# Scales copied in DRAM and loaded ahead of the stores, first low parts on VectorE, order of the last units changed, in a gated feed-forward kernel

**Profile.** How to read it: one execution, slowest core, us unless ns; L and a number is a source line. 1 busy time by engine, 2 the same in 40 slices (tenths; PEclk the granted TensorE clock), 3 DMA queues, 4 the chain that set the end, 5 groups by cost and what they waited for, 6 DMA issues and landing times.

```text
span 845.7 us, 9583 instructions
## 1 busy us (share of the span) xinstructions
PE 767.0 (91%) x3248; PEld 620.2 (73%) x3248; DVE 553.7 (65%) x705; ACT 422.1 (50%) x734; POOL 95.5 (11%) x81
## 2 busy tenths in 40 slices
PE   6379887878889999999999999998999999999997
PEld 5268665766668787777778887787878886888875
DVE  5665547646556567766677679575866769666575
ACT  3856234535534526375665726565755544343441
POOL 2441132232221202000000002000000002000000
PEclk9789999999899999999999999999999999999999
DMA  9714675775765659666551678565650786665552
GB/s 304 275 47 138 210 232 155 232 215 173 212 175 164 211 187 396 202 208 224 175 174 50 235 242 319 200 203 197 208 188 27 258 304 239 210 184 177 199 172 100
DMA packets 92144, 169.55 MB, mean 200 GB/s; under 512 B 8768, under 2 KB 25280, under 8 KB 91456
## 3 DMA queue, kind: packets, MB, share of 16 engines
q1 hardware_dynamic: 91808, 168.86, 60.8%
q10 hardware_dynamic: 288, 0.08, 0.0%
HBM read 129.05 MB, written 39.85 MB: 200 GB/s over the span
## 4 chain that ended last, share of the span: by engine, by line
PE 58%; DVE 14%; DMA 12%; ACT 8%; issue 5%; SPq 3%; DVEq 0%; ACTq 0%
PE ps L1073 19%; PE ps L1074 19%; PE ps L1075 19%; DMA scale<-in_scales 12%; ACT xt L364 4%; DVE x_lo L891 3%; DVE made L758 2%; DVE whole L749 2%; SPq L264 1%; DVE x_sum L795 1%; DVE x2p_lo L766 1%; ACT xm_hi L376 1%; SPq L258 1%; DVE xt L720 1%; DVE res L781 1%
## 5 line engine op out<-in xcount | busy, mean ns | idle before, releaser
L1073 PE MATMUL ps<-x_hi,ring 128*128 128x512 f32 x672 | 266.4, 396 | 18.6 <-ACT ps L481 10.2
L1074 PE MATMUL ps<-x_lo,ring 128*128 128x512 f32 x672 | 264.2, 393 | 0.0
L1075 PE MATMUL ps<-x_hi,ring 128*128 128x512 f32 x672 | 264.0, 393 | 0.0
L1073 PEld LDWEIGHTS ps<-x_hi,ring 128*128 128x128 f32 x672 | 127.6, 190 | 54.2 <-ACT ps L481 14.2
L1075 PEld LDWEIGHTS ps<-x_hi,ring 128*128 128x128 f32 x672 | 127.7, 190 | 26.9
L1074 PEld LDWEIGHTS ps<-x_lo,ring 128*128 128x128 f32 x672 | 127.7, 190 | 25.9
L364 ACT ACTIVATE xt<-xt,gated,gate_n 128x64 f32<-128x64 f32 x224 | 76.7, 428 | 104.5 <-DVE gated L714 104.5
L891 DVE TENSOR_TENSOR x_lo<-x_sum,x_hi 128x512 fp32r<-128x512 f32 (+1 forms) x96 | 82.8, 883 | 12.6 <-ACT x_hi L497 8.6
L473 ACT ACTIVATE f<-ps,bias 128x512 f32<-128x512 f32 x96 | 64.7, 690 | 41.2 <-PE ps L1075 41.2
L851 DVE TENSOR_TENSOR res<-ps,res 128x512 f32<-128x512 f32 x72 | 48.5, 688 | 30.7 <-PE ps L1075 30.7
L822 DVE TENSOR_TENSOR ps<-s,ps 128x512 f32<-128x512 f32 x48 | 33.3, 693 | 52.4 <-PE ps L1075 48.0
(11 more groups left out here) (79 smaller groups left out, 1049.9 us busy)
## 6 DMA issues: line engine op xcount, KB each, us to landing
ring<-made_w SPq DMA_DIRECT2D x336, 256.0 KB, 3.8
made_w<-made SPq DMA_DIRECT2D x16, 1280.0 KB, 5.9
xt<-in_x SPq DMA_DIRECT2D x32, 256.0 KB, 5.4
code<-in_codes SPq DMA_DIRECT2D x16, 512.0 KB, 7.6
scale<-in_scales SPq DMA_DIRECT2D x32, 256.0 KB, 8.2
res<-in_x SPq DMA_DIRECT2D x4, 2048.0 KB, 9.8
made_w<-plain SPq DMA_DIRECT2D x64, 128.0 KB, 6.1
out<-res SPq DMA_DIRECT2D x12, 512.0 KB, 5.7
```

What stands on the lines that cost most here:

```text
L1073: pe.matmul(dest, w_hi, a_hi, start=start, stop=False, skip_group_check=True)
L1074: pe.matmul(dest, w_hi, a_lo, start=False, stop=False, skip_group_check=True)
L1075: return pe.matmul(dest, w_lo, a_hi, start=False, stop=stop, skip_group_check=True)
```

**Starting point.**

- time, median of 3 runs: 848.18 us (842.65 to 849.38)
- profiled execution: 847.49 us, span 845.7 us
- granted TensorE clock, mean: 0.968
- TensorE (PE) busy: 767.0 us, 91%
- VectorE (DVE) busy: 553.7 us, 65%
- ScalarE (ACT) busy: 422.1 us, 50%
- GpSimd (POOL) busy: 95.5 us, 11%
- DMA: 169.55 MB, mean 200 GB/s

**Computes.**

```python
gate = relu(cond @ W3 + b3)                                   # 64 x 512
v    = (64 * x + x.sum(axis=1, keepdims=True)) * gate[:, None, :]
x1   = relu(v @ W2 + b2)
w_up   = ((w_up_q - 7.5) * repeat(w_up_scale, 64, axis=1)).T
w_down = ((w_down_q - 7.5) * repeat(w_down_scale, 64, axis=1)).T
x2   = relu(x1 @ w_up + b_up + x1 @ w_up_lora_a @ w_up_lora_b)
y    = x2 @ w_down + b_down + x2 @ w_down_lora_a @ w_down_lora_b
out  = x + y
```

**Patch.** The scales are copied once, eight times each, into a DRAM tensor `made_s`, and one transfer per unit loads from there (before: two broadcast transfers from the input). There are three scale buffers instead of two; scales of unit u+4 and codes of unit u+3 are issued ahead of the stores of unit u instead of behind them. In VectorE's list `dequantize(u + 2)` moves behind the first two tiles of unit u; TensorE's `low_rank(u + 2)` moves between the second and third tile of unit u. The low parts of `w2` and of the low-rank tables go from GpSimd to VectorE; the tables use three groups of 32 rows instead of four, and the low part of the wide one is made in two pieces. At the start, five of the eight modulations of `x` are on VectorE (before four) and three on ScalarE. The residual fix in blocks 1 to 3 goes from GpSimd (two operations on half of `res`) to VectorE, tile by tile. Modulations for the next block come one per unit, not two at a time. In the last block unit U7 comes ahead of both D2 units, the last two `x2` pairs lie where `x1` was, and their steps are spread anew. The diff, cut:

```diff
-            ("U", 5), ("U", 6), ("D", 2, 0), ("U", 7), ("D", 2, 1), ("D", 3, 0), ("D", 3, 1)]
+            ("U", 5), ("U", 6), ("U", 7), ("D", 2, 0), ("D", 2, 1), ("D", 3, 0), ("D", 3, 1)]
+
+
+    ON_DVE, ON_ACT = (0, 1, 2, 3, 5), (4, 6, 7)
+
+    def gate_no(s, t):
+        return ON_ACT.index(t) + 1 if s == 0 else len(ON_ACT) + 8 * (s - 1) + t + 1
...
+    MODULATED = [3, 4, 6, 7, 8, 10, 11, 12]
+
+
+    def x2_set(s, p):
+        return p % 2 + (2 if s == SBS - 1 and p >= NP - 2 else 0)
...
+        x2_place = [("x2", 0), ("x2", 28672), ("x1", 0), ("x1", 28672)]
+        x2_hi = [sb(f"x2_hi{v}", [P, 7, T], F32R, over, skip) for v, (over, skip) in enumerate(x2_place)]
+        x2_lo = [sb(f"x2_lo{v}", [P, 7, T], F32R, over, skip + 14336) for v, (over, skip) in enumerate(x2_place)]
+        x2_sum = [sb(f"x2_sum{v}", [P, 7, T], F32, over, skip + 14336) for v, (over, skip) in enumerate(x2_place)]
...
-        scale = [sb(f"scale{v}", [P, 1024], F32, "x2", 40960 + 4096 * v) for v in range(2)]
+        scale = [sb(f"scale{v}", [P, 1024], F32, "x2", 40960 + 4096 * v) for v in range(2)] + [sb("scale2", [P, 1024], F32, "s4")]
...
+        COPIES = 8
+        made_s = nc.dram_tensor("made_s", [UNITS, 2, COPIES, 1024], F32, kind="Internal").ap()
...
             def load_scale(u):
-                if u >= 2:
-                    sp.wait_ge(dequantized, u - 2 + 1)
-                for h in range(2):
-                    sp.dma_start(scale[u % 2][64 * h:64 * h + 64, :],
-                                 scales[uid(FIRST[u]), h:h + 1, :].to_broadcast([64, 1024])).then_inc(scale_loaded[u % 2], 16)
+                if u >= 3:
+                    sp.wait_ge(dequantized, u - 3 + 1)
+                rows = made_s[uid(FIRST[u])].rearrange("h c v -> (h c) v").unsqueeze(1)
+                sp.dma_start(scale[u % 3][:], rows.to_broadcast([2 * COPIES, P // 2 // COPIES, 1024])).then_inc(scale_loaded[u % 3], 16)
...
+                if k == 1:
+                    sp.dma_start(made_s, scales.unsqueeze(2).to_broadcast([UNITS, 2, COPIES, 1024])).then_inc(scales_copied, 16)
             sp.dma_start(raw_tables[:], tables[:]).then_inc(tables_loaded, 16)
+            load_x(0, KD)
+            load_x(0, KD + 1)
             load_codes(0)
+            sp.wait_ge(scales_copied, 16)
             load_scale(0)
-            for k in range(KD):
-                load_x(0, KD + k)
-            load_codes(1)
-            load_scale(1)
-            load_codes(2)
+            load_x(0, KD + 2)
+            load_x(0, KD + 3)
+            for u in (1, 2):
+                load_codes(u)
+                load_scale(u)
             sp.wait_ge(w2_split, KD)
             for k in range(KD):
                 sp.dma_start(made_w2[k], w2_in_ring[k][:].rearrange("p h v -> p (h v)").bitcast(F32)).then_inc(w2_stored, 16)
-            sp.wait_ge(tab_split, 3)
-            load_res(0)
+            load_scale(3)
             for u in range(UNITS):
-                if u + 2 < UNITS:
-                    load_scale(u + 2)
+                if u + 4 < UNITS:
+                    load_scale(u + 4)
+                if u + 3 < UNITS:
+                    load_codes(u + 3)
+                if u == 0:
+                    sp.wait_ge(tab_split, 3)
+                    load_res(0)
                 store_plain(u)
                 if 2 <= u < 10:
                     load_x(1, u - 2)
                 store_made(u)
...
-                if u + 3 < UNITS:
-                    load_codes(u + 3)
...
-                    if s < SBS - 1 and 3 <= n < 11:
-                        load_x(s + 1, n - 3)
+                    if s < SBS - 1 and n < 8:
+                        load_x(s + 1, n)
...
         def _(pool):
-            for k in range(KD):
-                pool.wait_ge(w2_cast, k + 1)
-                pool.tensor_tensor(w2_in_ring[k][:, 1, :], raw_w2[:, k, :], w2_in_ring[k][:, 0, :].bitcast(F32),
-                                   ALU.subtract).then_inc(w2_split, 1)
-
-            pool.wait_ge(tab_cast, 2)
-            flat, raw = lora[:].rearrange("p v d -> p (v d)"), raw_tables[:, 0:2 * D]
-            pool.wait_ge(w2_split, KD)
-            for n, q in enumerate((1, 3)):
-                rows = slice(q * QUAD, (q + 1) * QUAD)
-                pool.tensor_tensor(flat[rows, :], raw[rows, :], flat[rows, :].bitcast(F32), ALU.subtract).then_inc(tab_split, 1)
-                pool.wait_ge(tab_split, n + 1)
-            flat, raw = wide[:].rearrange("p h c -> p (h c)"), raw_tables[:, 2 * D:2 * D + NH * P]
-            pool.tensor_tensor(flat[2 * QUAD:P, :], raw[2 * QUAD:P, :], flat[2 * QUAD:P, :].bitcast(F32),
-                               ALU.subtract).then_inc(tab_split, 1)
-            pool.wait_ge(tab_split, 3)
-
...
-            for s in range(1, SBS):
-                pool.wait_ge(res_loaded, 16 * s + 16)
-                pool.tensor_tensor(res[:, 2:4, 1, :], res[:, 2:4, 1, :], res[:, 0:2, 1, :], ALU.subtract).then_inc(res_fixed, 1)
-                pool.wait_ge(res_fixed, 2 * s - 1)
-                pool.tensor_tensor(res[:, 2:4, 1, :], res[:, 2:4, 1, :], res[:, 2:4, 0, :], ALU.add).then_inc(res_fixed, 1)
-
         @block.vector
         def _(dve):
+            def w2_low(k):
+                dve.wait_ge(w2_cast, k + 1)
+                dve.tensor_tensor(w2_in_ring[k][:, 1, :], raw_w2[:, k, :], w2_in_ring[k][:, 0, :].bitcast(F32),
+                                  ALU.subtract).then_inc(w2_split, 1)
+
+
+            def lora_low():
+                rows, flat = slice(2 * QUAD, 3 * QUAD), lora[:].rearrange("p v d -> p (v d)")
+                dve.wait_ge(tab_cast, 1)
+                dve.tensor_tensor(flat[rows, :], raw_tables[rows, 0:2 * D], flat[rows, :].bitcast(F32), ALU.subtract).then_inc(tab_split, 1)
+
+            def wide_low(part, casts):
+                rows = slice(QUAD, 2 * QUAD)
+                dve.wait_ge(tab_cast, casts)
+                dve.tensor_tensor(wide_flat[rows, part], raw_wide[rows, part], wide_flat[rows, part].bitcast(F32),
+                                  ALU.subtract).then_inc(tab_split, 1)
...
             def dequantize(u):
                 dve.wait_ge(code_loaded[u % 3], 16 * (u // 3) + 16)
-                dve.wait_ge(scale_loaded[u % 2], 32 * (u // 2) + 32)
-                dve.scalar_tensor_tensor(out=whole[u % 3][:], in0=code[u % 3][:], scalar=-ZERO_POINT, in1=scale[u % 2][:],
+                dve.wait_ge(scale_loaded[u % 3], 16 * (u // 3) + 16)
+                dve.scalar_tensor_tensor(out=whole[u % 3][:], in0=code[u % 3][:], scalar=-ZERO_POINT, in1=scale[u % 3][:],
...
+            def fix_c22(s, dd):
+
+                to = res[:, dd + 2, 1, :]
+                dve.wait_ge(res_loaded, 16 * s + 16)
+                dve.tensor_tensor(to, to, res[:, dd, 1, :], ALU.subtract).then_inc(res_fixed, 1)
+                dve.wait_ge(res_fixed, 4 * (s - 1) + 2 * dd + 1)
+                dve.tensor_tensor(to, to, res[:, dd + 2, 0, :], ALU.add).then_inc(res_fixed, 1)
...
+            x_sum(0, 0)
+            x_shift(0)
+            x_modulate(0)
+            w2_low(0)
+            x_sum(0, 1)
+            x_shift(1)
+            x_low(0, 0)
+            x_modulate(1)
+            w2_low(1)
+            x_sum(0, 2)
+            x_shift(2)
+            x_low(0, 1)
+            x_modulate(2)
+            w2_low(2)
+            x_sum(0, 3)
+            x_shift(3)
+            x_low(0, 2)
+            x_modulate(3)
+            w2_low(3)
+            x_sum(0, 4)
+            x_gate(0, 4)
+            x_low(0, 3)
+            lora_low()
+            wide_low(slice(0, T), 2)
+            x_sum(0, 5)
+            x_shift(5)
+            x_modulate(5)
+            x_sum(0, 6)
+            x_gate(0, 6)
+            x_sum(0, 7)
+            x_gate(0, 7)
+            dequantize(0)
+            x_low(0, 4)
+            add_lora(0)
+            x_low(0, 5)
+            x1p_low(0, 0)
+            x1p_low(0, 2)
+            x_low(0, 6)
+            dequantize(1)
+            x_low(0, 7)
+            plain_low(0)
             dve.wait_ge(bias_loaded, 16)
             dve.scalar_tensor_tensor(out=b_c22, in0=b_down[:, 2:4], scalar=2.0, in1=b_down[:, 0:2], op0=ALU.mult,
                                      op1=ALU.subtract).then_inc(bias_done, 1)
-            for k in range(KD):
-                x_sum(0, KD + k)
-                x_gate(0, KD + k)
-                if k > 0:
-                    x_low(0, KD + k - 1)
-            dequantize(0)
-            x_low(0, 2 * KD - 1)
-            dequantize(1)
-            x1p_low(0, 0)
-            x1p_low(0, 2)
-            add_lora(0)
-            plain_low(0)
+            wide_low(slice(T, NH * P), 3)
+            add_lora(1)
...
                 if u < 14:
                     plain_low(u + 1)
-                    if u + 2 < UNITS:
-                        dequantize(u + 2)
                 evacuate(u, 0)
-                if u + 2 < UNITS:
-                    add_lora(u + 2)
                 evacuate(u, 1)
```

(159 more changed lines are left out.)

88 lines of the change are left out of this document (43 added, 45 removed).

**Predicted.** The prediction took the first block to be bound by a loop through the scale transfers, not by an engine. Gains of 35, 7, 2 and 2 us, 46 in sum, less 2 us of new waits, gave 848 - 44 = 804 us, range 786 to 828.

**Outcome.** New time over old: 0.9029, so faster.

The changed kernel takes 764.92 us (median of 4 runs, 764.35 to 765.55) against 848.46 us before: ratio 0.9029, 95% interval 0.8987 to 0.907, faster by 83.5 us. The forecast was 804 us, between 786 and 828 us: right in direction, but the gain was nearly twice the 44 us forecast.

The account below looks back on a forecast made before the run.

Parts of the forecast that it names:

- what bounded the first block: First block: a loop through one scale transfer per unit, 8.1 us of 15.4 us; TensorE and the transfers stand next.
- the first block, 35 us forecast: First block: breaking the loop saves 3.2 us per unit over some 11 units, 35 us.
- 12.2 us per unit: First block: reckoned time per unit once the loop breaks, 3.2 us less than 15.4 us.
- a transfer share of 0.70 over 15.4 us: First block: transfers take 10.8 us of every unit, close to full, beside TensorE's 11.2 us.
- the forecast's own 11 units: First block: the number of units, some 11, over which 3.2 us each was to be saved.
- the start, 7 us forecast: Start: low parts on VectorE cut TensorE's 9.1 us wait for GpSimd, with about 5 us new VectorE work; 7 us gained.
- 2 us for fix and modulations: Blocks 1 and 2: the residual fix and single modulations smooth them a little, 2 us.
- 2 us for the end: Last 46 us: TensorE idles 6.5 us, of which the new order and the places in x1 save 2 us.
- the 2 us of new waits: Whole kernel: some 2 us of new waits, taken off the 46 us sum of gains.
- the lost clock in the first block: First block, 100 to 220 us: 392 matmuls would need 87 us undisturbed instead of 120, 11.2 us per unit.

**Why the prediction was right in direction and too small by half.**

**The main cause of the measured outcome.** The kernel before lost time wherever TensorE waited, and the largest loss was a loop in the first block, where the 16 weight units are made: SyncE issued a unit's scales behind stores that waited for VectorE's last split, the transfer took 8.1 us, and dequantization waited for it, so a unit took 14.7 us on average (15.4 us in the steady part). With the loads' new issue order, buffers and copies alone, put into the old kernel, it took 809.9 instead of 848.9 us, and its units 215.9 instead of 250.6 us. The changed kernel needs 204.7 us for them, 11.4 us each, which is close to TensorE's own pace: 90 matmuls in an undisturbed 20 us are 0.222 us each, and the 50 of a unit 11.2 us. The second cause lies in blocks 1 to 3, where waits for ScalarE's copies and for VectorE's low parts went: the residual fix and the modulations put back together made the changed kernel 24.3 us slower.

**Right: what bounded the first block.** The prediction read from the chain of waits that one scale transfer per unit lay on the path, and that TensorE would stand next when it was gone. Both hold. It says that the scales stand behind the stores of the unit before the last; in SyncE's list they stand behind those of the third unit before, which leaves the loop as it is, one transfer per unit.

**Too small: the first block, 35 us forecast, 45.9 us measured.** The forecast took 12.2 us per unit instead of TensorE's 11.2 us, because a transfer share of 0.70 over 15.4 us made 10.8 us of every unit and looked close to full. That step failed: the share rose to 0.91 between 60 and 100 us and TensorE was busy 40.00 of 40 us there. With the measured 11.4 us the forecast's own 11 units give 44 us. The 12.2 us did appear, with the new loads alone in the old kernel, but by chance, as the transfers weren't what it lost time to: their share reached 1.01 in 10 us through which TensorE was busy. One part of its loss was a clock of 0.72 between 60 and 70 us, behind the waits of the start (35 matmuls instead of 48, at 0.222 us each some 3 us). The other parts came with waits like one of 2.51 us for the low part of a unit's result, which stood behind ScalarE's modulation of `x` for block 1. The rest of the change (dequantization behind the first two tiles, low-rank matmuls between the second and third, the gates of block 1 ahead of the dequantization, the new start) brought 11.2 us more in the units, and the forecast had no term for it. Which of these moves it was, no run separates; the trace points at the place of the gates. The parts overlap: with the issue order alone put back into the changed kernel the time rose by 17.0 us only, as the loop came back at 13.1 us per dequantization, but the first three units didn't pass through it, and a unit took 12.6 us on average.

**About right: the start, 7 us forecast, 9.6 us measured.** In the kernel before, GpSimd's low part of the wide table held TensorE 9.1 us and also held up VectorE: an operation on 128x8 took 3.75 us under it, 0.17 us otherwise.

```profile
30.22 4.83 POOL L678 TENSOR_TENSOR wide<-raw_tables,wide 64x2048 fp32r<-64x2048 f32 x1
...
31.32 3.75 DVE L714 TENSOR_TENSOR gated<-sums,gate 128x8 f32<-128x8 f32 x1
```

Both are gone after the change, but TensorE's waits for the low parts of `x` at the start grew from 4.3 to 10.9 us, and no run put GpSimd's low parts back alone, so the 9.6 us are those of the whole new start. The copies of the scales took part of the gain back: without them, and without SyncE's wait for them, the first plain matmul came at 45.6 instead of 49.7 us and the kernel took 760.4 us. The forecast neither counted this cost nor asked what the copies were worth; eight copies are no part of the gain.

**The worst step: blocks 1 to 3, 2 us for fix and modulations and 2 us for the end, 26.5 us measured.** The step that failed is the 2 us for the residual fix and the single modulations. The forecast took them for smoothing and gave no reason for the size, though the trace of before listed their price in these blocks: seven waits for ScalarE's copy, 10.2 us, and four for VectorE's `x_lo`, 7.5 us. With the modulations alone put back in pairs, the changed kernel took 780.1 us, 15.2 us more (14.0 of them in blocks 1 to 3 of the profiled execution); with the residual fix alone back on GpSimd 775.6 us, 10.7 us more (7.7 in these blocks); with both 789.2 us, 24.3 us more (23.5 in these blocks), and blocks 1 and 2 were again as long as before. The 2 us for the end fit: 1.2 to 4.2 us are left over in block 3. No later stretch shows the 2 us of new waits that the forecast took off.

**Why waits of 10.2 us cost 14 us.** With the modulations put back in pairs, blocks 1 and 2 grew by 14.0 us (6.7 and 7.3). The waits make 10.2 of them. Two stretches of 20 us, each with a wait of 2.26 us, had a mean clock of 0.91 and 72 and 71 matmuls in 17.74 busy us; at 0.222 us each these would have taken 16.0 and 15.8 us, so the lower clock cost an estimated 3.7 us. The same wait doesn't always cost it. Two stretches of the kernel before, both with 2.3 us of waits:

```profile
390.00:410.00 20.00, 17.73 (x71) 14.16 (x70) 10.98 (x18) 11.39 (x27) 0.00 (x0) 0.91 0.49 165
570.00:590.00 20.00, 17.74 (x79) 14.38 (x78) 11.27 (x20) 11.21 (x27) 0.00 (x0) 1.00 0.64 211
```

The kernel before had three such stretches at 0.91 or 0.92 in blocks 1 to 3; with the new loads alone it had one there, and these blocks, with the same code and nearly the same waits, took 4.5 us less. What decides it, no run shows. The forecast priced the lost clock in the first block, by reckoning from the undisturbed pace (the clock from 100 to 220 us was 0.93, after the change 1.00), but not in the later ones.

**Why GpSimd's fix reached TensorE.** In the trace of before, VectorE's `x_lo` operation on 128x512, 0.69 us otherwise, took 2.85 us while GpSimd's second operation ran (2.69 us), and TensorE waited 2.17 us for it:

```profile
336.17 2.69 POOL L698 TENSOR_TENSOR res<-res 128x1024 f32<-128x1024 f32 x1
336.56 2.85 DVE L891 TENSOR_TENSOR x_lo<-x_sum,x_hi 128x512 fp32r<-128x512 f32 x1
...
339.46 0.50 PE L1073 MATMUL ps<-x_hi,ring 128*128 128x512 f32 x1 [2.17 <-DVE x_lo L891]
```

The VectorE operation ended 0.55 us after GpSimd's, as if it had begun only then. The Trainium skill's page "SBUF — State Buffer", section "SBUF: two separate sides", says that a GpSimd operation that reads SBUF and a VectorE operation with two SBUF inputs take a shared port pair by an exclusive lock, and that the loser stands still for the whole instruction; this trace agrees, with 2.85 us against 0.69 us. After the change the longest `x_lo` on 128x1024 is 1.23 us. The work itself cost VectorE little: its busy time is 554.5 us, before 553.7 us.

**What to carry to other kernels.**

Find the transfer that is issued behind a store and waited for in every round: give its destination one more buffer and issue it ahead of the store (no run here tells what the third buffer is worth by itself), and only then ask whether copies help. When one bound falls, price the rest by the waits of the bounding engine, all of them over the whole span, and add the lost clock: here 18 us of small waits in blocks 1 to 3 fell to under 3 us, and these blocks became 26.5 us shorter. Work that GpSimd does "for free" beside VectorE has the price of what VectorE can't do meanwhile.

**What the runs showed of the hardware.**

- VectorE operations with two SBUF inputs stood still while GpSimd ran operations of 2.7 to 4.8 us with two inputs from SBUF: 2.85 to 2.90 us instead of 0.69 us on 128x512, and 3.75 us instead of 0.17 us on 128x8.
- Reading one 4 KB row of DRAM for 64 partitions was no slower than reading one of eight copies for 8 partitions: with either the unit took 11.4 us, and the one transfer from the copies landed after 8.0 us in the median, each of the two broadcasts of half the size after 7.4 us.
- A transfer share of 0.70 was no limit: the traffic of the changed kernel ran at 0.91 and 272 GB/s over 40 us with TensorE fully busy.
- The matmuls' clock fell after some short waits of TensorE and not after others: stretches of 20 us with 2.3 us of waits had 0.91 in one case and 1.00 in another of the same kernel. In the undisturbed stretch of 380 to 400 us it was 1.00.
